# Laying out anew the projections at the end of a batch's attention: half heads 22 to 28

### What is the reference?

```python
x = x + tanh(g_xattn) * attention(layernorm(x), ctx, ctx, mask)   # q = xn@Wq+bq, k = ctx@Wk+bk, v = ctx@Wv+bv
# scores = q@k^T / sqrt(HD), masked, softmax; (attn @ v) @ Wo + bo
x = x + tanh(g_ffn) * ffn(layernorm(x))                            # one expert of 8 per batch, W1, gelu, W2, Wo
```

### What does the change do?

Three things. The table is laid out anew for half heads 22 to 28: each of 22 to 26 has one turned tile at most; q's products begin at 23, and k's second half moves to 28. The products of q and k take the lower half of the activations last, and wait for the upper half only before the first product, for the lower half before the ninth. SyncE sends the q rows of a group's first head as soon as q is split, and then, head by head, the other rows, q's three before k's three.

```diff
-            21: [("xt", 2, 0, 0, ALL)], 22: [("xt", 3, 2, 0, ALL), ("ct", 0, 1, 0, ALL)],
-            23: [("ct", 1, 0, 0, ALL)], 24: [("q", 0, 2, 0, 4), ("ct", 2, 1, 0, ALL)], 25: [("ct", 3, 0, 0, ALL), ("q", 0, 2, 4, 8)],
-            26: [("q", 0, 2, 8, ALL)], 27: [("k", 0, 1, 0, ALL)], 28: [("v", 0, 0, 0, 4)],
+            21: [("xt", 2, 0, 0, ALL)], 22: [("xt", 3, 2, 0, ALL)],
+            23: [("ct", 0, 1, 0, ALL), ("q", 0, 0, 0, 4)], 24: [("ct", 1, 2, 0, ALL), ("q", 0, 0, 4, 6)],
+            25: [("ct", 2, 1, 0, ALL)],
+            26: [("q", 0, 0, 6, ALL), ("ct", 3, 2, 0, ALL)], 27: [("k", 0, 1, 0, 6)], 28: [("k", 0, 1, 6, ALL), ("v", 0, 0, 0, 4)],
...
-        R_BANK = (1, 2, 1, 1)
+        R_BANK = (1, 2, 2, 1)
+        EARLY = 1
...
+            def stack_group(n, g):
+
+                wait_apart(sp, qk_evac, n_qk(n, g, 0))
+                for j in range(EARLY):
+                    used(n, g, j)
+                    stack_rows(q_stack, q_st, Q_HALF, j)
                 wait_apart(sp, qk_evac, n_qk(n, g, 1))
...
+                for j in range(G):
+                    used(n, g, j)
+                    if j >= EARLY:
+                        stack_rows(q_stack, q_st, Q_HALF, j)
+                    stack_rows(k_stack, k_st, K_HALF, j)
...
+                if lower is not None:
+                    pairs = pairs[:DT] + pairs[2 * DT:] + pairs[DT:2 * DT]
...
+                    if lower is not None and m == 2 * DT:
+                        wait(pe, *lower)
...
-                    if not is_k and part[0] == 0:
-                        wait(pe, xt_evac, n_tok(n, TT - 1))
-                    elif part[0] == 0:
-                        wait(pe, ct_evac, n_tok(n, TT - 1))
+                    if part[0] == 0:
+                        wait(pe, ct_hi if is_k else xt_hi, n_tok(n, TT - 1))
```

More of the change, by code:

```diff
@@ L262, in stack_rows, with used @@
                                  from_halves[order[b]][j * HD:(j + 1) * HD].bitcast(F32)).then_inc(stacked[j], 16)
[L264 to L270, removed]
-                wait_apart(sp, qk_evac, n_qk(n, g, 1))
[L273 to L279, removed]
+            def used(n, g, j):
+                wait_apart(sp, s_full, n_tile(n, G * g + j, TT - 1) - G * TT)
+            def stack_group(n, g):
[3 more added lines that the diff above has]
+                    stack_rows(q_stack, q_st, Q_HALF, j)
+                wait_apart(sp, qk_evac, n_qk(n, g, 1))
+                for j in range(G):
[3 more added lines that the diff above has]
+                    stack_rows(k_stack, k_st, K_HALF, j)
             def body(i, prev, cur, nxt):
@@ L284, in body @@
                         opening(0)
[L285 to L290, removed]
+                    stack_group(i, g)
+                if nxt:
+                    stack_group(i + 1, 0)
                 if cur and not nxt:
@@ L443, in reciprocals, with product @@
                 last[R_BANK[g]] = (r_copied, n_group(n, g))
-            def product(out, lhs, rhs, part, last_tile=None):
+            def product(out, lhs, rhs, part, last_tile=None, lower=None):
                 pairs = [(a(t), b(t)) for a, b in three_products(lhs, rhs) for t in range(DT)]
+                if lower is not None:
+                    pairs = pairs[:DT] + pairs[2 * DT:] + pairs[DT:2 * DT]
                 if last_tile is not None:
@@ L465, in job @@
                     is_k = int(kind == "k")
-                    if not is_k and part[0] == 0:
-                        wait(pe, xt_evac, n_tok(n, TT - 1))
-                    elif part[0] == 0:
-                        wait(pe, ct_evac, n_tok(n, TT - 1))
+                    if part[0] == 0:
+                        wait(pe, ct_hi if is_k else xt_hi, n_tok(n, TT - 1))
                     w, act_t = ((wq, xnT), (wk, ctxT))[is_k]
-                    mm = product(out, feature(w, k), whole(act_t), part)
+                    lower = (ct_evac if is_k else xt_evac, n_tok(n, TT - 1))
+                    mm = product(out, feature(w, k), whole(act_t), part, None, lower)
                     full, read = qk_full, (qk_evac, n_qk(n, k, is_k))
@@ L510, in body @@
                             part = [0, part[1]]
-                            last[2] = (qk_evac, n_qk(0, 0, 0))
+                            last[2] = (ct_evac, n_tok(0, 3))
                         if n is not None:
                             if not prev and kind in ("q", "k", "v"):
-                                part_of = kind if kind == "v" or k or slot < 24 else kind + "0"
+                                part_of = kind if kind == "v" or k or slot < 22 else kind + "0"
                                 pe.wait_ge(w_split, N_PART[part_of])
```

### What does the profiler show before the change?

How to read it: one execution, slowest core, us unless ns; L and a number is a source line. 1 busy time by engine, 2 the same in 40 slices (tenths; PEclk the granted TensorE clock), 3 DMA queues, 4 the chain that set the end, 5 groups by cost and what they waited for, 6 DMA issues and landing times.

```text
span 2822.6 us, 51040 instructions
## 1 busy us (share of the span) xinstructions
PE 2715.6 (96%) x15264; PEld 2113.2 (75%) x15264; DVE 1786.9 (63%) x3848; ACT 2010.3 (71%) x3482; POOL 368.3 (13%) x481
## 2 busy tenths in 40 slices
PE   7999999999999999999999999989999999999999
PEld 5677777777767777677777776757888888888887
DVE  6666656666566665665656656576666676676663
ACT  5878778777777777777878778765556555665553
POOL 1011111111111111111111111011100011001100
PEclk9999999999999999999999999989999999999999
DMA  5233323333242333333333324242233322323231
GB/s 161 77 101 95 103 67 105 91 99 98 72 119 79 96 93 82 108 89 94 95 95 96 104 69 113 78 139 101 90 125 118 115 89 97 141 104 104 89 138 42
DMA packets 140040, 280.13 MB, mean 99 GB/s; under 512 B 37280, under 2 KB 38816, under 8 KB 139792
## 3 DMA queue, kind: packets, MB, share of 16 engines
q1 hardware_dynamic: 117840, 207.04, 24.4%
q0 software_dynamic: 22080, 71.86, 8.4%
HBM read 144.55 MB, written 33.55 MB: 63 GB/s over the span
## 4 chain that ended last, share of the span: by engine, by line
PE 84%; DVE 5%; issue 4%; ACT 3%; DMA 2%; SPq 2%; DVEq 0%; POOL 0%; ACTq 0%; POOLq 0%
PE f_lin L992 30%; PE a_lin L453 22%; PE a_psT L418 13%; PE a_psC L431 8%; PE a_psS L408 7%; DMA a_k_stack<-a_k_st_lo 2%; DVE a_prob L619 2%; ACT a_prob L546 1%; PE a_lin L441 1%; ACT a_pT L559 1%; PE a_lin L490 1%; PE f_lin L999 1%; SPq L278 1%; DVE a_k_st_lo L635 1%; SPq L279 1%
## 5 line engine op out<-in xcount | busy, mean ns | idle before, releaser
L619 DVE CUSTOM_DVE_ANT_0 a_prob<-a_psS,a_maskb 128x512 f32<-128x512 f32 x1024 | 666.2, 688 | 658.2 <-PE a_psS L408 628.2
L546 ACT ACTIVATE a_prob<-a_prob,a_nbias 128x512 f32<-128x512 f32 x1024 | 732.0, 718 | 121.9 <-DVE a_nbias L619 108.1
L418 PE MATMUL a_psT<-a_ident,a_prob 128*128 128x128 f32 x4096 | 543.0, 276 | 57.3 <-ACT a_pT L559 44.9
L559 ACT ACTIVATE a_pT<-a_psT 128x1024 f32<-128x1024 f32 x505 | 516.8, 1023 | 105.4 <-PE a_psT L418 101.3
L418 PEld LDWEIGHTS a_psT<-a_ident,a_prob 128*128 128x128 f32 x4096 | 471.3, 142 | 136.9 <-ACT a_pT L559 72.4
L408 PE MATMUL a_psS<-a_k_stack,a_q_stack 96*128 96x512 f32 x1024 | 374.6, 444 | 19.5 <-DMA a_k_stack<-a_k_st_lo 10.7
L431 PE MATMUL a_psC<-a_pT,a_v 128*32 128x512 f32 x2048 | 237.1, 604 | 6.0 <-ACT a_pT L559 4.8
L992 PE MATMUL f_lin<-f_hT_hi,f_w_hi 128*128 128x512 f32 x512 | 204.6, 400 | 0.2 <-issue 0.2
L992 PE MATMUL f_lin<-f_xnT_hi,f_w_hi 128*128 128x512 f32 x512 | 199.3, 389 | 1.5 <-DVE a_spare L646 1.5
L992 PE MATMUL f_lin<-f_hT_lo,f_w_hi 128*128 128x512 f32 x512 | 200.5, 392 | 0.0
L992 PE MATMUL f_lin<-f_hT_hi,f_w_lo 128*128 128x512 f32 x512 | 200.4, 391 | 0.0
(11 more groups left out here) (158 smaller groups left out, 4732.0 us busy)
## 6 DMA issues: line engine op xcount, KB each, us to landing
f_raw<-in_L_ffn_W SPq DMA_DIRECT2D x128, 512.0 KB, 5.2
a_q_stack<-a_q_st_hi SPq DMA_DIRECT2D x512, 64.0 KB, 2.0
a_k_stack<-a_k_st_hi SPq DMA_DIRECT2D x512, 64.0 KB, 2.0
a_tile<-in_x POOLq DMA_DIRECT2D x92, 256.0 KB, 4.1
a_q_stack<-a_q_st_lo SPq DMA_DIRECT2D x256, 64.0 KB, 2.0
a_k_stack<-a_k_st_lo SPq DMA_DIRECT2D x256, 64.0 KB, 2.0
f_base<-x SPq DMA_DIRECT2D x16, 1024.0 KB, 5.5
out<-f_base SPq DMA_DIRECT2D x64, 256.0 KB, 2.0
```

Source lines behind the costliest of these rows:

```text
L418: mm = nc.tensor.transpose(psT[:, qt % 2, kt * P:(kt + 1) * P], prob[:, qt, kt * P:(kt + 1) * P], ident[:])
L546: nc.scalar.activation(prob[:, qt], prob[:, qt], ACT.Exp, bias=nbias[:, h % 2, qt:qt + 1], scale=-1.0, accum_out=rsum[:, qt, h:h + 1]).the ...
L559: nc.scalar.activation(out, psT[:].rearrange("p q (k c) -> p q k c", k=TT), ACT.Copy).then_inc(t_evac, 1)
L619: nc.vector.tensor_tensor_reduce(prob[:, qt], psS[:, qt % 2], maskb[:, qt], -SCALE, 3e38, ALU.add, ALU.min, nbias[:, h % 2, qt:qt + 1]).th ...
```

### How fast was the old version?

| | before |
|---|---|
| median of 3 runs | 2818.99 us |
| lowest and highest | 2815.9 and 2821.32 us |
| profiled execution, own time | 2824.16 us |
| its span in the profile | 2822.6 us |
| TensorE busy | 2715.6 us, 96% |
| ScalarE busy | 2010.3 us, 71% |
| VectorE busy | 1786.9 us, 63% |
| mean granted TensorE clock | 0.988 |
| TensorE's waits for ScalarE's copies of turned tiles (L559), whole span | 44.9 us in 67 waits |
| TensorE's waits for rows of `k_stack` by DMA, whole span | 10.7 us in 14 waits |

### What happened to the run time?

Faster: a run takes 0.92% less time than it did.

| | before | after |
|---|---|---|
| median | 2819.19 us (4 runs) | 2793.24 us (4 runs) |
| lowest and highest | 2815.9 and 2821.32 us | 2790.93 and 2794.82 us |
| profiled execution, own time and span | 2824.16 and 2822.6 us | 2791.98 and 2790.4 us |
| TensorE busy | 2715.6 us | 2693.5 us |
| mean granted clock | 0.988 | 0.997 |

The ratio is 0.9908, with a 95% interval of 0.9891 to 0.9925: 26 us faster. The profiled execution of before was one of its slower ones, so the two spans differ by 32.2 us. What follows is read from one profiled execution of each kernel.

The account below looks back on a forecast made before the run. At a batch's end ScalarE (always busy) and TensorE (idle, then low clock) were nearly level limits. Gains of 0.61 + 0.70 + 1.7 us, less 1.2, leave 1.8 us; 15 boundaries give 2819 - 27 = 2792 us, between 2774 and 2811.

Parts of the forecast that it names:

- The wait for k rows goes (0.70 us a boundary): At half head 24, which starts 0.70 us late: with only three sends following k, this wait should go.
- The clock stays up (1.7 us at each of 15 boundaries): In the 6.40 us after half heads 21 to 23, the granted clock of 0.73 costs about 1.7 us, to be won back.
- Four q products in TensorE's idle time keep the clock up: Four q products moved into TensorE's idle time at half head 23 should keep the clock up, worth 1.7 us.
- One ScalarE copy less in the stretch that ScalarE fills gives 0.61 us: Half head 22 loses its second turned tile, so one copy of 0.61 us leaves the stretch where ScalarE is always busy.
- 1.2 us are given back, for two waits: Taken off per boundary: value products wait for ScalarE's last kept tile, k's products for the last context tile's upper half.
- The sum of 1.8 us a boundary, 27 us: Net gain per batch boundary, 3.0 us gross less 1.2 us; 15 boundaries make 27 us.
- The way to a slower kernel, k's end a half head later: k ends in half head 28, leaving 5.0 us for sends and landing of up to 5.4 us; chance of slower 0.09.
- The price of 2834 us: Time if k's landing is 1 us or more late and the clock falls elsewhere for 1.5 us, at 15 boundaries.

### Why was the prediction right, and where a step of it failed?

The forecast was 2792 us within 2774 to 2811 us, the measurement 2793.24 us against 2819.19 us before. The main cause is that TensorE stood idle a little less at each batch boundary: it no longer waits for the k rows of half head 24, and its clock no longer falls behind that wait. In the profile of before the waits add up to 10.7 us over 15 boundaries, and the clock fell at 9 of them, which cost 1.52 us each, 13.7 us. Together that is 24.4 of the 32.2 us between the two profiled spans. With SyncE's new order of sends alone, and the old table and products, the kernel took 2797.29 us, and its trace has neither such a wait nor a fall of the clock at any of the 15 boundaries.

Two stretches of each batch changed: the one from half head 17 to 25, in which the wait and the falls of the clock lay, and the one behind it, from 25 to half head 1 of the next batch.

- *The wait for k rows goes (0.70 us a boundary).* Right: 10.7 us of such waits in the whole span before, 0.71 us a boundary; 1.8 us after, all of it at the start of the first batch.
- *The clock stays up (1.7 us at each of 15 boundaries).* Right in kind, too large: 1.52 us at 9 boundaries is 0.91 us on average. I read one batch and took it for all. Four products whose results nobody reads, put into half head 23 of the kernel before, show that the clock counts by itself: in one and the same batch the wait was 0.75 us against 0.70 us before, the falls went from 9 to 1 in all, and the kernel took 2811.92 us, 0.3% less. The Trainium skill, "TensorE: Matmul & The Clock Gate", Part 1, states that "the default state is throttled, and activity releases the throttle"; by that rule useless products would help, and the trace agrees: a mean granted clock of 0.94 without them in the stretch from half head 17 to 25 of that batch, 1.00 with them.
- *Four q products in TensorE's idle time keep the clock up.* This step failed. With q kept out of half head 23 the kernel took 2792.59 us, the same, at a clock of 1.00; and with the new order of sends alone the clock held with no product moved. The move of the products into half head 23 is worth nothing; either the new order of sends or the new table and product order is enough for the clock.
- *One ScalarE copy less in the stretch that ScalarE fills gives 0.61 us.* The stretch from half head 17 to 25 did get shorter where there was neither wait nor low clock, from 28.12 to 27.34 us, but the copy is not shown as the reason. With the new order of sends and that one copy cut to 128x8 (0.19 us) the stretch stayed at 28.12 us: the wait for ScalarE fell by 0.4 us, and a wait for VectorE, which had still to read a context tile in the PSUM bank needed next, took its place. In the kernel after, TensorE's waits for ScalarE in the stretch are as long as before, 2.3 us, and its busy time is 0.80 us shorter, as two q products and a turned tile moved behind half head 25. ScalarE and VectorE also have less to do there; which share each of these has was not tried one by one.
- *1.2 us are given back, for two waits.* The waits are there, 0.7 us of the value products for ScalarE and 0.2 us of k for the upper half, but the price was too high: the stretch from 25 to 1 grew from 403.4 to 409.3 us over 15 boundaries, 0.39 us each, for the 0.8 us of TensorE's work that moved there. With the new order of sends alone TensorE stood idle for 1.4 us in that stretch, and in the kernel after for 1.1 us: part of the moved work fills that gap. Against the order of sends alone the net gain of table and product order is 5.3 us in the sums of both stretches, and 4.05 us between medians that were taken at different times.
- *The sum of 1.8 us a boundary, 27 us.* The two stretches of the profiles give (849.5 - 819.4) / 15 = 2.0 us, and so do the terms as measured: 0.78 + 0.71 + 0.91 - 0.39. That the forecast came within 2 us is in part luck: 0.8 us too much for the clock and 0.8 us too much given back cancelled.
- *The way to a slower kernel, k's end a half head later.* It did not come, because of the new order of sends: k's lower half is ready 4.4 us before the next batch's first scores, where I had allowed 5.0 us, against 7.5 us before. With the new table and the old order of sends these scores waited 1.21 us; with q's rows sent ahead they wait for nothing. The price of 2834 us did not follow from its own terms either: 1 us and 1.5 us lost against 1.8 us won are 0.7 us a boundary, about 2830 us.
- *What the prediction left out.* The table depends on the later wait for the lower halves. With the old order of products, and the lower halves waited for ahead of the first, the kernel took 2867.48 us, 74 us more: k stood idle 2.63 us, q 1.53 us, and the clock fell again, behind k, in 10 of 15 batches.

The two parts overlap: the order of sends alone gave 0.73%, table and product order alone 0.76%, both together 0.92%. Each removes the falls of the clock, and that can be won only once.

### What carries over to other kernels?

When a short wait of TensorE is followed by products at half speed, price the two apart and count in how many passes of the loop it happens; one pass is no average. Where a copy waits for two results, send what depends on the first as soon as it is there, so that only half the sends follow the second. When a product moves up right behind its last input, its order of terms should follow the order in which that input's halves get ready; here waiting for both halves first cost 74 us.

### What did the runs show of the hardware?

The clock fell behind stretches in which no single wait of TensorE was longer than 1.3 us: over half heads 21 to 23 it was busy 6.67 of 9.60 us, and the next 6.40 us ran at a mean granted clock of 0.73, part of them at the lower of the two levels (1.2 and 2.4 GHz). It didn't fall each time: of the kernel before's 15 boundaries, with the same instructions, it fell at 9. Behind waits for k rows of 0.6 us it fell at one boundary and not at another, and behind waits of 1.0 us likewise. What decides between them stays open.

The kernel before spread widely: 13 runs of it beside four of the experiments took 2813.05 to 2825.64 us, while the kernel with the new order of sends alone took 2795.14 to 2798.12 us in 4 runs. That the falls of the clock make the spread is not shown: with table and product order alone the clock held at all 15 boundaries of the profiled execution too, and 4 runs took 2794.29 to 2801.74 us.

Before half head 24 of the profiled batch the last k rows landed 3.60 us after their send was issued, where the median over all such sends is 2.0 us; why was not tried.
